# Cross-attention and gated feed-forward over 16 batches: the order of work on every engine as a table of slots in place of lags and shifts

### What does this kernel compute?

```python
def _L0_xattn_ref(query, key, value, Wq, bq, Wk, bk, Wv, bv, Wo, bo, temperature):
    Q = (query @ Wq.T + bq).reshape(B, Nq, H, D).transpose(0, 2, 1, 3)
    K = (key @ Wk.T + bk).reshape(B, Nkv, H, D).transpose(0, 2, 1, 3)
    V = (value @ Wv.T + bv).reshape(B, Nkv, H, D).transpose(0, 2, 1, 3)
    scores = jnp.einsum('bhqd,bhkd->bhqk', Q, K) * SCALE
    scores = scores / temperature
    attn = jax.nn.softmax(scores, axis=-1)
    out = jnp.einsum('bhqk,bhkd->bhqd', attn, V)
    out = out.transpose(0, 2, 1, 3).reshape(B, Nq, C)
    return out @ Wo.T + bo
...
    wg = _dequant(w_gate, x.dtype)      # integers times 1/127
    gate = jnp.einsum('bsd,hd->bsh', x, wg)
    up = jnp.einsum('bsd,hd->bsh', x, wu)
    h = jax.nn.silu(gate) * up
    return jnp.einsum('bsh,dh->bsd', h, wd)
...
    x = x + _L0_xattn_ref(_layernorm(x, axis=-1), ctx_1024, ctx_1024, ...)
    x = x + _L0_ffn_ref(_layernorm(x, axis=-1), w_gate, w_up, w_down)
```

### Which lines change?

Steps, lags and shifts are gone. For each kind of work SLOTS gives, in the order of its batches (and of its pieces in a batch), the slot in which it stands on its own engine; each engine goes through its own number of slots (LENGTH). The orders of the first five and the last four batches are set anew by it. The loads, constants and weight conversions at the start have slots too (START), among them the first loads on SyncE, the memset of v_one and the split of the key weight on VectorE, which stood ahead of the steps before. Two waits are added: rsqrt on GpSimd waits for the normalization of the batch before, and the aggregation of the statistics on VectorE waits for the norm_bias of the batch before. The instructions themselves and the banks of PSUM stay as they are. The diff, cut:

```diff
-JOBS = [
-    ("k", 0, -53, 3),
-    ("normT1", 0, -50, 1),
-    ("q", 0, -45, 1),
-    ("v", 0, -39, 0),
...
-LAG = {
-    "load ctx": -90, "load x": -90, "ctx lo": -77, "rsqrt1": -75, "ctx hi": -70, "stats1": -70, "var1": -66,
-    "norm1": -55, "k hi": -52, "normT1 hi": -51, "k rest": -50, "normT1 lo": -49, "k rows": -46, "k mid": -43,
-    "q hi": -40, "q rows": -37, "k third": -37, "q rest": -37, "v": -35, "q mid": -33, "q third": -31,
...
-SHIFT = {
-    "A": {0: 5, 1: 2, 3: -1, 14: -1, 15: -1},
...
-    "k mid": {0: -9, 1: -14, 2: -7, 3: -8, 13: -10, 14: 2, 15: 2},
-    "max": {0: 1, 2: -1, 14: -2, 15: -2},
-    "norm1": {0: -54, 1: -13, 2: -1, 3: -15, 15: -2},
...
+BANKS = {
+    ("k", 0): 3, ("normT1", 0): 1, ("q", 0): 1, ("v", 0): 0, ("shift", 0): 2, ("attQ", 0): 3, ("attQ", 1): 1, ("attT", 0): 3, ("wo", 0): 0,
...
+PIECES = {
+    "A": 8, "B": 8, "pv": 2, "gateup": 6, "down": 2, "attQ": 2, "exp": 8, "pv copy": 2, "tanh": 6, "hid hi": 6, "max": 8, "y": 2,
+    "rsum": 2, "gate": 6, "hid": 6, "hid lo": 5, "k rows": 3, "q rows": 3,
...
+PAIRED = ("k", "k hi", "k rest", "k mid", "k third", "load ctx", "ctx hi", "ctx lo")
+LENGTH = {"PE": 576, "ACT": 507, "DVE": 611, "POOL": 161, "SP": 184}
...
+    "squares": "5 6 8 9 10 16",
+    "int hi": "4 7 8",
+    "ones rows": "0",
+    "weight k": "1",
+    "weight q": "7",
+    "weight v": "10",
+    "v ones": "11",
+    "weight o": "13",
+    "int lo": "15 16 20",
+    "load wk": "0",
+    "load wq": "10",
+    "load wd": "17 18",
...
+SLOTS = {
+    "k": "0 23 71 132 205 275 346 417",
+    "normT1": "1 4 20 36 59 97 138 174 210 244 278 313 349 384 419 457",
+    "q": "2 7 26 48 73 106 144 181 216 249 285 320 356 391 431 466",
+    "v": "3 13 24 46 75 110 148 183 224 255 291 326 362 397 432 471",
+    "A": "11 12 14 15 17 18 19 21 27 29 30 33 35 37 39 40 51 52 57 58 62 63 66 67 76 77 80 84 90 91 99 100 107 109 117 122 123 127 130 135 143 146 147 150 151 "
...
+    "k hi": "1 19 51 100 166 230 293 356",
+    "norm1": "2 5 13 18 34 49 86 133 152 185 225 257 288 320 351 367",
+    "normT1 hi": "3 11 17 30 45 73 107 141 169 200 231 262 294 325 357 388",
+    "q hi": "6 12 20 35 55 81 114 147 179 209 242 272 305 335 371 397",
+    "q mid": "9 14 25 38 60 89 123 153 183 217 249 280 312 341 374 405",
+    "k mid": "10 22 63 120 172 239 302 362",
+    "stats1": "2 4 8 18 47 51 83 110 146 160 258 296 333 371 408 426",
+    "var1": "3 6 14 22 48 58 101 115 159 202 264 302 339 374 415 430",
+    "k rest": "5 36 72 133 210 282 357 435",
+    "normT1 lo": "9 17 33 50 67 100 138 179 214 249 287 324 362 399 437 476",
+    "q rest": "12 21 41 52 77 107 151 184 223 260 298 335 373 410 454 487",
+    "max": "23 24 25 26 28 29 30 31 38 39 40 42 43 44 45 46 53 54 59 60 62 63 65 66 73 74 76 79 89 91 96 97 111 116 117 120 122 123 128 132 143 147 148 154 156 "
...
+    "rsqrt1": "2 3 4 8 12 16 27 29 45 59 68 78 89 98 109 117",
+    "k third": "5 11 22 42 60 79 99 119",
+    "q third": "6 7 10 13 19 31 39 49 58 71 81 91 101 111 122 129",
+    "load ctx": "1 27 44 61 75 76 123 144",
+    "load x": "2 3 4 19 34 35 52 53 67 68 99 113 124 134 136 151",
+    "k rows": "20 24 25 26 29 30 36 40 42 46 47 48 58 62 64 66 69 71 78 82 83 86 87 89 96 97 98 103 108 109 116 118 119 127 129 130 138 140 141 148 150 152 159 161 "
...
+    "q rows": "21 22 23 28 31 32 37 38 39 49 50 51 57 59 63 70 73 74 79 80 81 90 91 92 94 95 100 110 111 112 120 121 122 131 132 133 142 143 145 154 155 157 163 165 "
...
...
 @lru_cache(None)
-def when(kind, ahead, every, parts):
-
-    steps = {}
-    for n in range(BATCHES):
-        for k in range(parts):
-            steps.setdefault(TURN * n + ahead + k * every + SHIFT.get(kind, {}).get(n, 0), []).append((n, k))
-    return steps
+def places(kind):
+
+    parts = PIECES.get(kind, 1)
+    batches = HALVES if kind in PAIRED else ALL
+    return {int(slot): (batches[at // parts], at % parts) for at, slot in enumerate(SLOTS[kind].split())}
 
 
 def due(kind, step, parts=1):
 
-    return when(kind, LAG[kind], EVERY.get(kind, 0), parts).get(step, [])
+    return [places(kind)[step]] if step in places(kind) else []
+
+
+@lru_cache(None)
+def start(kind):
+
+    return [int(slot) for slot in START[kind].split()]
 
 
 def jobs_at(step):
 
-    return [(kind, idx, n, bank) for kind, idx, ahead, bank in JOBS for n, _ in when(kind, ahead, 0, 1).get(step, []) if kind != "k" or n % 2 == 0]
+    return [(kind, idx, n, BANKS[kind, idx]) for kind in JOB_KINDS for n, idx in due(kind, step)]
 
 
 def count(n, per, k):
@@ -163,9 +198,9 @@
         eng.wait_ge(sem, value)
 
 
-def steps(step):
-
-    for i in range(FIRST, LAST + 1):
+def steps(engine, step):
+
+    for i in range(LENGTH[engine]):
...
-            load_x(0)
-            load_weight("k", wkT)
-            load_ctx(0)
-            sp.dma_start(bk_col[:], bk).then_inc(bk_in, 16)
-            sp.dma_start(temp_row[:], temp.rearrange("h a b -> (a b) h").to_broadcast([P, H])).then_inc(temp_in, 16)
-            sp.dma_start(temp_col[:], tempc).then_inc(temp_in, 16)
-            sp.dma_start(bq_col[:], bq).then_inc(temp_in, 16)
-            load_weight("q", wqT)
...
 
                 pool.wait_ge(got, count(n, 1, 1))
+                at_least(pool, (xn1_done, xn2_done)[which], n)
                 nc.gpsimd.tensor_tensor(minus_mean[:, which], zero_col[:], meanvar[:, which, :, 0], ALU.subtract)
                 nc.gpsimd.tensor_tensor(vareps[:, which], meanvar[:, which, :, 1], eps_col[:], ALU.add).then_inc(eps_sem, 1)
...
-            for r in range(RING):
-                last = nc.vector.memset(v_one[r][:], 1.0)
-            last.then_inc(v_ones_set, 1)
-            dve.wait_ge(weight_in["k"], 16)
-            split_weight("k", wk)
...
             def norm_var(which, n, var_sem):
 
+                at_least(dve, (norm1, norm2)[which], n)
                 for t in range(QT):
                     last = nc.vector.bn_aggr(meanvar[:, which, t], stats[:, which, t])
                 last.then_inc(var_sem, 1)
...
             def step(i):
-                if i == START["weight q"]:
+                if i in start("v ones"):
+                    for r in range(RING):
+                        last = nc.vector.memset(v_one[r][:], 1.0)
+                    last.then_inc(v_ones_set, 1)
+                if i in start("weight k"):
+                    dve.wait_ge(weight_in["k"], 16)
+                    split_weight("k", wk)
+                if i in start("weight q"):
                     scale_query_weight()
                     split_weight("q", wq)
...
```

More of the change, by code:

```diff
@@ L43 @@
-LAG = {
[3 rows of a table removed]
[L47 to L51, removed]
-}
-EVERY = {
-    "rsum": 1, "k rows": 4, "q rows": 2, "exp": 4, "A": 4, "B": 4, "max": 4, "pv": 16, "pv copy": 15,
-    "tanh": 4, "gate": 4, "hid": 4, "hid hi": 4, "hid lo": 2, "y": 4,
-}
+HALVES = range(0, BATCHES, 2)
@@ new lines @@
+ALL = range(BATCHES)
+BANKS = {
+    ("k", 0): 3, ("normT1", 0): 1, ("q", 0): 1, ("v", 0): 0, ("shift", 0): 2, ("attQ", 0): 3, ("attQ", 1): 1, ("attT", 0): 3, ("wo", 0): 0,
+    ("normT2", 0): 3, ("gateup", 0): 2, ("gateup", 1): 0, ("gateup", 2): 1, ("gateup", 3): 2, ("gateup", 4): 3, ("gateup", 5): 0,
+    ("down", 0): 2, ("down", 1): 1,
+}
+PIECES = {
+    "A": 8, "B": 8, "pv": 2, "gateup": 6, "down": 2, "attQ": 2, "exp": 8, "pv copy": 2, "tanh": 6, "hid hi": 6, "max": 8, "y": 2,
+    "rsum": 2, "gate": 6, "hid": 6, "hid lo": 5, "k rows": 3, "q rows": 3,
+}
@@ L59 @@
+PAIRED = ("k", "k hi", "k rest", "k mid", "k third", "load ctx", "ctx hi", "ctx lo")
+LENGTH = {"PE": 576, "ACT": 507, "DVE": 611, "POOL": 161, "SP": 184}
+JOB_KINDS = ("k", "normT1", "q", "v", "shift", "attQ", "attT", "wo", "normT2", "gateup", "down")
 START = {
-    "load wv": -96, "load wo": -44, "load bv": -116, "load bo": -21, "weight q": -72, "weight o": -25,
-    "weight v": -51, "ones rows": -133, "load wg": (-57, -51), "load wu": (-47, -45), "load wd": (-42, -40), "int hi": (-46, -29, -21),
@@ new lines @@
+    "squares": "5 6 8 9 10 16",
+    "sum": "25",
+    "read": "32",
+    "int hi": "4 7 8",
[6 more added lines that the diff above has]
+    "int lo": "15 16 20",
+    "tell": "34",
+    "told": "37",
+    "load wk": "0",
+    "load bk": "5",
+    "load temp": "6",
+    "load tempc": "8",
+    "load bq": "9",
+    "load bv": "7",
+    "load wq": "10",
+    "load wv": "11",
+    "load wo": "12",
+    "load wg": "13 14",
@@ L126 @@
+    "load wu": "15 16",
+    "load wd": "17 18",
+    "load bo": "43",
+}
+SLOTS = {
[87 rows of a table added]
 }
[L127 removed]
 @lru_cache(None)
[L131 to L137 removed]
+def places(kind):
+    parts = PIECES.get(kind, 1)
+    batches = HALVES if kind in PAIRED else ALL
+    return {int(slot): (batches[at // parts], at % parts) for at, slot in enumerate(SLOTS[kind].split())}
@@ L330, in build @@
         before, holder = {}, {}
-        for step in range(FIRST, LAST + 1):
+        for step in range(LENGTH["PE"]):
             for kind, idx, n, bank in jobs_at(step):
```

(86 more changed lines are left out.)

56 lines of the change are left out of this document (2 added, 54 removed), and 85 rows, old and new, of tables (SHIFT, SLOTS).

### What does the profiler show before the change?

How to read it: one execution, slowest core, us unless ns; L and a number is a source line. 1 busy time by engine, 2 the same in 40 slices (tenths; PEclk the granted TensorE clock), 3 DMA queues, 4 the chain that set the end, 5 groups by cost and what they waited for, 6 DMA issues and landing times.

```text
span 407.6 us, 9738 instructions
## 1 busy us (share of the span) xinstructions
PE 363.9 (89%) x3398; PEld 326.9 (80%) x3398; DVE 298.2 (73%) x734; ACT 256.2 (63%) x564; POOL 158.7 (39%) x282
## 2 busy tenths in 40 slices
PE   0567578799999999999999999999998999998984
PEld 0566465688999899989999898999997988787984
DVE  6974657678878877787788778888777686745743
ACT  2353366577776767676777686767766675756442
POOL 3133313264434443343426263626353061613322
PEclk9979689999999999999999999999999999999989
DMA  6999595536523753184525591739137622010000
GB/s 174 294 101 155 76 157 88 87 76 123 101 65 77 141 118 78 33 161 110 112 58 89 124 157 32 141 53 159 26 84 83 113 31 81 15 42 2 27 27 27
DMA packets 61749, 37.68 MB, mean 92 GB/s; under 512 B 34049, under 2 KB 61185, under 8 KB 61697
## 3 DMA queue, kind: packets, MB, share of 16 engines
q1 hardware_dynamic: 61696, 36.99, 47.4%
HBM read 14.04 MB, written 4.19 MB: 45 GB/s over the span
## 4 chain that ended last, share of the span: by engine, by line
PE 67%; DMA 11%; SPq 6%; DVE 5%; ACT 4%; issue 3%; POOL 3%; ACTq 0%; DVEq 0%
PE ps_w L807 28%; DMA qs<-q 9%; PE ps_w L800 9%; PE ps_o L936 6%; PE ps_b L920 6%; PE ps_a L910 6%; SPq L395 5%; PE ps_w L792 5%; PE ps_w L819 4%; PE ps_w L840 3%; DMA ks<-k 1%; ACT probs L545 1%; DVE ks L695 1%; POOL hidT L463 1%; DMA probs<-wkT 1%
## 5 line engine op out<-in xcount | busy, mean ns | idle before, releaser
L463 POOL TENSOR_TENSOR hidT<-hid,hidT 128x256 fp32r<-128x256 f32 x80 | 58.9, 738 | 124.7 <-ACT hidT L538 124.7
L807 PE MATMUL ps_w<-xn2T,wg 128*128 128x256 f32 x384 | 103.0, 301 | 0.2 <-DVE xn2T L632 0.2
L807 PE MATMUL ps_w<-xn2T,wu 128*128 128x256 f32 x384 | 96.2, 282 | 0.0
L545 ACT ACTIVATE probs<-ps_b 120x512 f32<-120x512 f32 x128 | 76.0, 593 | 22.8 <-PE ps_b L920 22.5
L710 DVE TENSOR_REDUCE negmax<-ps_a 128x4 f32<-128x480 f32 x128 | 82.8, 648 | 8.7 <-PE ps_a L910 8.4
L807 PEld LDWEIGHTS ps_w<-xn2T,wg 128*128 128x128 f32 x384 | 72.9, 190 | 1.5 <-issue 0.5
L807 PEld LDWEIGHTS ps_w<-xn2T,wu 128*128 128x128 f32 x384 | 73.1, 190 | 0.0
L910 PE MATMUL ps_a<-ks,qs 96*128 96x120 bf16 x512 | 49.9, 222 | 12.0 <-DMA qs<-q 7.5
L556 ACT ACTIVATE tanh_g<-ps_w 128x256 f32<-128x256 f32 x96 | 36.8, 383 | 37.2 <-PE ps_w L807 35.9
L807 PE MATMUL ps_w<-wd,hidT 128*128 128x256 f32 x384 | 55.8, 293 | 3.0 <-POOL hidT L463 2.6
L920 PE MATMUL ps_b<-qs,ks 98*120 98x256 bf16 x256 | 50.6, 279 | 4.6 <-ACT probs L545 3.2
(11 more groups left out here) (93 smaller groups left out, 602.9 us busy)
## 6 DMA issues: line engine op xcount, KB each, us to landing
qs<-q SPq DMA_DIRECT2D x96, 128.0 KB, 4.5
ks<-k SPq DMA_DIRECT2D x96, 60.0 KB, 2.6
x_tok<-x SPq DMA_DIRECT2D x16, 256.0 KB, 4.5
x_res<-x SPq DMA_DIRECT2D x16, 256.0 KB, 4.6
out<-y SPq DMA_DIRECT2D x16, 256.0 KB, 2.5
ctx_raw<-ctx SPq DMA_DIRECT2D x16, 120.0 KB, 4.3
y<-wgT SPq DMA_DIRECT2D x2, 384.0 KB, 5.7
x<-wuT SPq DMA_DIRECT2D x2, 384.0 KB, 6.7
```

Of the source, the lines that this page charges most:

```text
L463: nc.gpsimd.tensor_tensor(hidT[:, 1, f], hid[:, f % 2], hidT[:, 0, f].bitcast(F32), ALU.subtract).then_inc(hid_lo, 1)
L545: nc.scalar.activation(probs[0:NKV, e % PROBS], ps_b[0:NKV], ACT.Exp).then_inc(exp_done, 1)
L807: last = nc.tensor.matmul(dst, lhsT, rhs, start=(start and k == 0), stop=(stop and k == len(terms) - 1), skip_group_check=True)
```

### What were the times without the change?

| | |
|---|---|
| time, median of 3 runs | 408.36 us (408.34 to 411.02) |
| profiled execution, its span | 407.6 us |
| TensorE (PE) busy | 363.9 us, 89% |
| VectorE (DVE) busy | 298.2 us, 73% |
| ScalarE (ACT) busy | 256.2 us, 63% |
| GpSimd (POOL) busy | 158.7 us, 39% |
| chain that ended last | PE 67%, DMA 11%, SyncE's queue 6%, DVE 5%, ACT 4% |

### Did it help?

New time over old: 0.9731, so faster.

| | before | after |
|---|---|---|
| median of 4 runs, us | 408.55 (408.34 to 411.02) | 399.03 (397.30 to 400.55) |
| ratio, 95% interval | | 0.9731 (0.9694 to 0.9769) |
| span of the profiled execution, us | 407.6 | 398.2 |
| TensorE busy, us | 363.9 | 364.7 |
| TensorE idle, us (span less busy) | 43.7 | 33.5 |

A forecast was written before the change was run, and what follows sets the result against it. It held that the start of the first scores of batches 0 and 1 counts, the middle being full: 408.36 - 4.5 (start) - 1 (tail) + 1 (row copies), near 404; 403 us with later ramp stalls partly closed, range 398 to 409.

The forecast's parts named there:

- the end was priced at 1 us at most: Tail of the run, where TensorE idles a little after 370 us: the new tables gain no more than 1 us.
- nothing was to be had: Middle, 130 to 340 us: no gain, as TensorE is busy 206.65 of 210 us and most batches keep their order.
- The lever at the start: Start of the first scores: batch 0 only 2 us earlier, batch 1 some 4 to 5 us; 4.5 us in the sum.
- later stalls of the ramp: Ramp, fifth and seventh slices called worst: stalls partly closed, taking the forecast from near 404 to 403 us.
- that case: Strongest other way: loads ahead of the query weight and the integer-weight chain push first scores to about 36 us; time near 412 us.
- The earlier query weight: VectorE at the start: memsets moved under the weight transfer, so the query weight is split some 1.5 to 2 us earlier.
- The maxima of batch 0: VectorE: all eight maxima ahead of the second key rest, freeing about 3 us; batch 1 starts some 4 to 5 us earlier.
- The deduction of 1 us for SyncE's queue of row copies: SyncE's single queue of row copies, unchanged in number: about 1 us taken back from the gain.

### Why was the prediction right in sign and wrong in size?

The forecast was 403 us, 5.4 us below 408.36 us; measured were 9.5 us.

**What causes the measured gain.** The order of work on five in-order queues, at the two ends of the run. TensorE's busy time is the same (363.9 and 364.7 us); its idle time falls by 5.5 us in the first 100 us and by 4.7 us behind 300 us. With the new order in the first half alone the kernel took 405.7 us, with the new order in the last half alone 405.3 us, against 410.0 us for the kernel before beside them; the ratios 0.9892 and 0.9855 multiply to 0.9749, near the 0.9731 of the whole change. What the traces show inside these stretches is that queues stood at an item whose producer comes late on another engine, while ready work was behind it.

**What a single move costs, and where.** With the query product of batch 2 put back behind three score groups of batch 1, and nothing else changed, the time rose from 399.0 to 403.7 us (by 3.2 us, where each is set against the kernel before measured beside it, 408.55 and 410.0 us). ScalarE and VectorE stood for 4.2 and 1.8 us at the parts of that query, TensorE for 1.5 us for an exponential behind them, and the maxima of batch 1 came 2.4 us later. Some 2 us more came right behind, where TensorE ran at the lower level of its clock from 56 to 63 us, and at the full one in the changed kernel. Over the whole run the loss is not idle time of TensorE but slower matmuls: it was busy 370.1 and not 364.7 us, and idle 31.6 and not 33.5 us. The four runs with the product put back had mean granted clocks of 0.952 to 0.959, the four of the changed kernel 0.968 to 0.978. That the stop brought the clock down fits these rows, but no run isolates it. The same holds for the two orders that lost (next table): most of their loss stands in TensorE's busy time. For the whole change it does not, as the busy times are the same.

**The step that failed: the end was priced at 1 us at most.** It is worth 4.7 us: with the new order in the last half alone the kernel took 405.3 us, against 410.0 us beside it. The prediction read the end from the page's slices and from one window, 130 to 340 us, busy 98.4%, of which it said that nothing was to be had. That window has 3.35 us of idle time before and 0.95 us after. One wait makes up over half of it: 1.8 us at 312 us, for the query rows of batch 14. The list of TensorE's waits behind 300 us names it, together with 2.2 us for exponentials, and with the new end both are gone. The prediction didn't draw on that list. With the new order only up to the first scores of batch 14 the kernel took 407.7 us, so about half of the 4.7 us comes from that part and the rest from the last two batches. The last stretch of all, from the end of the last gate and up products to the end, is 8.8 us long before and 8.9 us after, and there the reading that nothing was to be had holds.

**The lever at the start was the wrong one, though its sum was near.** The prediction held that what counts is how early the first scores start, and forecast them 2 us earlier, for a gain of 4.5 us with those of batch 1. They started 3.4 us later (36.8 us against 33.4 us), those of batch 1 5.4 us later, and the start still gained 4.3 us. That the start's term came out near was luck. One more us was added for later stalls of the ramp because "the fifth and seventh slices are worst"; the page has 5 tenths in the fifth and 8 in the seventh, more than in its neighbours, so the seventh was misread. The runs leave nothing of a rule that ties the time to the first scores (busy, idle and clock are TensorE's in the profiled execution; the kernel before took 409.5 to 410.0 us beside the last six runs):

| run | first scores of batches 0 and 1, us | busy, us | idle, us | clock | time, us |
|---|---|---|---|---|---|
| before | 33.4, 45.3 | 363.9 | 43.7 | 0.975 | 408.5 |
| changed kernel | 36.8, 50.7 | 364.7 | 33.5 | 0.968 | 399.0 |
| changed, middle parts of q and k ahead of integer weights | 34.1, 45.8 | 365.4 | 30.8 | 0.968 | 398.1 |
| changed, query product of batch 2 put back | 36.2, 48.9 | 370.1 | 31.6 | 0.952 | 403.7 |
| new order in the first half only | 37.1, 49.5 | 366.0 | 36.7 | 0.970 | 405.7 |
| new order before the first scores only | 35.6, 50.0 | 373.7 | 40.6 | 0.946 | 413.7 |
| new order from the first scores to the middle only | 39.7, 53.4 | 367.9 | 38.0 | 0.949 | 406.3 |
| new order up to the scores of batch 0 only | 36.7, 48.1 | 373.7 | 47.2 | 0.939 | 423.4 |

**Why the first scores came later.** The prediction named this as a risk, and it came about: the middle parts of q and k of batch 0 stood behind all three integer weights on ScalarE and began at 24.1 and 24.7 us (23.1 and 16.8 us before), the third parts on GpSimd at 28.0 and 29.0 us (21.7 and 23.8 us before), and GpSimd was slowed besides (below). The time it gave to that case, 412 us, was wrong: the first scores came at 36.8 us and the kernel took 399.0 us. The earlier query weight didn't come either: the product started at 17.7 us, as before. The three memsets moved under the transfer put off the split of the key weight by 3.2 us (it ended at 8.7 and not 5.5 us). VectorE then stood 2.13 us at the first key rest, which now comes ahead of the query weight, so the query weight was split at 16.3 us, against 16.0 us before:

```profile
12.67 0.84 DVE L660 SCALAR_TENSOR_TENSOR k_rest<-ps_w,bk_col,k 128x240 f32<-128x240 f32 x2 [2.13 <-ACT k L548]
```

**The maxima of batch 0.** The prediction saw that VectorE stood at the second key rest (for 3.47 us) with four maxima of batch 0 behind it, and that the new order would end this. It did: the eight maxima take 8 us (37 to 45 us) and not 12 us (from 33.8 to 45.5 us). That is the same kind of block as at the query product of batch 2, and it was the right thing to look for. What it gives by itself no run shows. With the order up to there new and the rest old the kernel took 423.4 us, but there the join put a load of SyncE at a place that it has in neither kernel: GpSimd's bias addition waited 16.8 us for a load, the third parts and row copies of batch 2 stood behind it, and TensorE waited 8.7 us for those rows.

**The deduction of 1 us for SyncE's queue of row copies** had nothing under it. TensorE's waits for query rows fell from 7.5 us before to 0.5 us after over the whole run, at an unchanged number of copies; a single wait of 3.6 us for key rows, ahead of the first scores, is new.

**What stays open.** How the 4.3 us of the start divide among the moves between batches 1 and 4 wasn't tried beyond the one query product. Putting back that product alone costs 3 to 5 us, about what the whole start gains, so such moves aren't terms that add. How the part of the last two batches gains its 2.4 us wasn't tried, nor what a move costs at an unchanged clock. The new order before the first scores costs 3.7 us in front of the old ramp and nothing measurable in front of the new one (405.7 us with it, 406.3 us without, where the runs of the latter lie between 403.2 and 409.9 us).

### What carries over to other kernels?

In a pipeline of in-order queues, look for the item at which an engine stands while ready work waits behind it, on every engine and at both ends; how early the first result of a stage comes is no measure of when the last one does. A stretch that is 98% busy over 200 us can still hide the wait that is worth taking away: read the list of waits behind each stage boundary, not the share. A reordering must be judged whole: half of a good order in front of half of an old one can be slower than either (423.4 us, where the whole new order took 399.0 us and the whole old one 408.5 us), as the join can make an order on one queue that neither had. And compare TensorE's busy time and clock between two orders as well as its idle time: the one product put back cost 3.5 us of span with 1.9 us less idle time.

### What did the runs show of the hardware?

GpSimd slows down severalfold beside some of VectorE's instructions. In the changed kernel a subtraction of 128x2 elements, which takes 0.20 us elsewhere, takes 1.62 us while VectorE forms the low part of an integer weight; in the run with the middle parts of batch 0 ahead of the integer weights, the third part of k takes 2.59 us beside the same kind of instruction, and 1.09 to 1.17 us elsewhere:

```profile
9.76 0.20 POOL L485 TENSOR_TENSOR minus_mean<-zero_col,meanvar 128x2 f32<-128x2 f32 x1 [2.03 <-DVE meanvar L673]
...
23.54 1.73 DVE L692 TENSOR_TENSOR wg<-y,wg 128x1536 fp32r<-128x1536 int32 x1
23.70 1.62 POOL L485 TENSOR_TENSOR minus_mean<-zero_col,meanvar 128x2 f32<-128x2 f32 x1 [8.52 <-DVE meanvar L673]
```

The subtraction ends 0.05 us behind VectorE's instruction (25.32 and 25.27 us). VectorE's instruction there has two inputs in SBUF. The Trainium skill, GPSIMD Engine Reference, section 1, Specifications, says that GpSimd shares its SBUF interfaces with VectorE, with contention where a VectorE instruction has two SBUF inputs. With that sentence the trace agrees (1.62 us against 0.20 us).

TensorE's clock cost time in the runs that lost. With the new order before the first scores only, TensorE ran at the lower of its two levels throughout 40 to 60 us, though it was busy 6.45 and 9.06 of each 10 us there:

```profile
40.00:50.00 10.00, 6.45 (x38) 5.36 (x38) 6.78 (x17) 3.63 (x7) 2.28 (x5) 0.50 0.98 134
50.00:60.00 10.00, 9.06 (x52) 7.70 (x53) 5.09 (x11) 4.31 (x10) 4.83 (x8) 0.50 0.43 68
```

In the first 100 us that run has 28.7 us of idle time, less than the kernel before (31.2 us), and yet ran 527 matmuls against 581: its granted clock is 0.81 against 0.91. Over the whole run it idles 3.1 us less than the kernel before and is busy 9.8 us longer with the same 3398 matmuls. So in this execution the loss stands wholly in matmuls that took longer. What brought the clock down, no run isolates.
